# Path stage of a four-layer GNN kernel: accumulators opened with complete products and no closing ones, both roots before the third copy, one coefficient pass for two groups, a ring of 12 terms, first attribute load one group sooner

## What was changed

The opening products are complete groups of their own (`stop=True`); the path products add to what is there, and the eight closing products and their semaphore go. Both copying engines wait for the last path product. The root of the second group comes before the third copy of sums instead of the fifth, and VectorE computes scale and shift of both groups in one chain of six instructions on 128x8 instead of two chains on 128x4. The ring of terms goes from 8 to 12. The first attribute load waits for the gathered rows of group 0 instead of group 1.

```diff
+def norm_coefficients_pair(nc, v, norm, g):
+    y, half = (tile[:].rearrange("p a b -> p (a b)") for tile in (norm.scale, norm.half))
+    mean, var = (norm.mv[:].rearrange("p a b s -> p (a b) s")[:, :, s] for s in range(2))
+    v.wait_ge(norm.rooted, group_done(g + 1))
+    n = [0]
+    def link(ins):
+        n[0] += 1
+        ins.then_inc(norm.step, 1)
+        v.wait_ge(norm.step, g * 5 + n[0])
+    link(nc.vector.reciprocal(y, norm.root[:].rearrange("p a b -> p (a b)")))
+    finish_rsqrt(nc, link, y, half, var, LN_EPS)
+    nc.vector.scalar_tensor_tensor(norm.shift[:].rearrange("p a b -> p (a b)"), mean, -1.0, y, ALU.mult, ALU.mult).then_inc(norm.ready, 2)
+    v.sem_inc(norm.step, 5)
...
-TERMS = 8
+TERMS = 12
...
-                sp.wait_ge(gathered[1], GT * 16)
+                sp.wait_ge(gathered[0], GT * 16)
                 load_attr(0)
...
                     if batch:
                         v.wait_ge(summed, BT * batch)
+                    v.wait_ge(accumulated, PATHS * (batch + 1))
                     for n in range(4, 8):
-                        v.wait_ge(closed, 8 * batch + n + 1)
                         nc.vector.tensor_copy(o_bank(n), bank(n)).then_inc(taken_v, 1)
                     if batch + 2 < BATCHES:
                         statistics(2 * batch + 5)
-                        for g in (2 * batch + 4, 2 * batch + 5):
-                            norm_coefficients(nc, v, norm, g, g % 2, GT)
+                        norm_coefficients_pair(nc, v, norm, 2 * batch + 4)
...
+                    a.wait_ge(accumulated, PATHS * (batch + 1))
                     for n in range(4):
-                        a.wait_ge(closed, 8 * batch + n + 1)
                         nc.scalar.copy(o_bank(n), bank(n)).then_inc(taken_a, 1)
                     for k in range(BT):
                         col = batch * BT + k
-                        if k % GT == 0 and batch + 2 < BATCHES:
-                            g = 2 * batch + 4 + k // GT
+                        if k in (0, 2) and batch + 2 < BATCHES:
+                            g = 2 * batch + 4 + k // 2
                             norm_root(nc, a, norm, t, g, g % 2, GT)
...
-                        nc.tensor.matmul(bank(n), nothing_row[:, 0:P], nothing_row[:], start=True, stop=False)
+                        nc.tensor.matmul(bank(n), nothing_row[:, 0:P], nothing_row[:], start=True, stop=True)
...
-                        nc.tensor.matmul(total[:, DS(segment * (BT * EXT), BT * EXT)], t.ident[:], term[:, done % TERMS, :], start=False, stop=False).then_inc(accumulated, 1)
-                    for n in range(8):
-                        nc.tensor.matmul(bank(n), nothing_row[:, 0:P], nothing_row[:], start=False, stop=True).then_inc(closed, 1)
+                        nc.tensor.matmul(total[:, DS(segment * (BT * EXT), BT * EXT)], t.ident[:], term[:, done % TERMS, :], start=False, stop=True, skip_group_check=True).then_inc(accumulated, 1)
```

More of the change, by code:

```diff
@@ L1973, in path_products @@
         relued, multiplied, accumulated = sem("relued"), sem("multiplied"), sem("accumulated")
-        closed, taken_a, taken_v, widened, summed, copied = (sem(s) for s in ("closed", "taken_a", "taken_v", "widened", "summed", "copied"))
+        taken_a, taken_v, widened, summed, copied = (sem(s) for s in ("taken_a", "taken_v", "widened", "summed", "copied"))
         def bank(n):
```

## What the kernel has to compute

```python
def _L2_gnn_ref(x_nodes, x_edges, path_coeffs, src, dst, path_indices):
    # N_SEG = 16, EXTENT = 32, N_PATHS = 64
    x1 = x_nodes[src].reshape(-1, N_SEG, EXTENT)
    x2 = x_edges.reshape(-1, N_SEG, EXTENT)
    i1, i2, i3 = (path_indices[:, 0], path_indices[:, 1], path_indices[:, 2])
    contrib = path_coeffs[None, :, None] * x1[:, i1, :] * x2[:, i2, :]
    edge_out = jnp.zeros((x2.shape[0], N_SEG, EXTENT), x_nodes.dtype).at[:, i3, :].add(contrib)
    return jnp.zeros((n_nodes, OP_SIZE), x_nodes.dtype).at[dst].add(edge_out.reshape(-1, OP_SIZE))
...
h = jnp.maximum(_layernorm(x, axis=-1), 0.0)
x = x + _L2_gnn_ref(h, edge_attr_512, L2_gnn_path_coeffs, src, dst, L2_gnn_path_indices)
```

## The kernel as it stood

| what | value |
|---|---|
| median of three runs | 2929.21 us |
| the profiled execution's own time / its span | 2936.11 / 2934.2 us |
| mean granted clock of TensorE | 0.92 |
| TensorE busy, share of the span | 2505.1 us, 85% |
| VectorE busy, share of the span | 1883.1 us, 64% |
| path stage: first gather to first gather of the next stage | 2033.45 to 2303.97 us |
| opening products start, batches 1 to 4 | 2113.53, 2157.17, 2200.90, 2243.40 us |
| path products (128 passes of TensorE), third batch | 27.89 us |
| sums (16 passes of TensorE), batches 0 to 4 | 8.75, 9.47, 10.11, 8.59, 8.80 us |
| start to start of passes of the sums, second batch: early / late | 0.85 / 0.43 us |
| attribute loads of 2 MB: issue to landing, least / median / most | 8.2 / 13.3 / 18.5 us |

### Its profile

One profiled execution on the slowest core, in us unless ns is written; L12 is line 12 of the kernel. 1 busy time (PEld: TensorE's weight loads), 2 busy tenths in 40 slices (PEclk: granted clock), 3 DMA queues, 4 the chain that ended last, 5 costly groups with the idle time before them and its releaser, 6 DMA issues. The chain is left out here.

```text
span 2934.2 us, 38245 instructions
## 1 busy us (share of the span) xinstructions
PE 2505.1 (85%) x11495; PEld 1971.2 (67%) x11495; DVE 1883.1 (64%) x4253; ACT 1152.9 (39%) x1921; POOL 989.1 (34%) x964
## 2 busy tenths in 40 slices
PE   6759999998999997444999749996799499996998
PEld 3327888887888886421877517885567288885887
DVE  7566666665644555344888406775787366656887
ACT  2264444444433433346555421111222244433554
POOL 0242111104754002224322243232422467652444
PEclk8789999999999998567999879998899699997999
DMA  3287666665889766987776498996734568867774
GB/s 123 88 289 246 219 221 220 217 230 185 333 323 402 291 237 228 412 310 280 256 237 211 142 342 263 304 324 211 216 71 79 139 149 182 163 108 222 239 247 158
DMA packets 268918, 669.01 MB, mean 228 GB/s; under 512 B 29204, under 2 KB 32475, under 8 KB 255574
## 3 DMA queue, kind: packets, MB, share of 16 engines
q1 hardware_dynamic: 162186, 366.12, 35.2%
q0 software_dynamic: 65792, 178.28, 24.3%
q10 hardware_dynamic: 40800, 122.89, 10.9%
HBM read 382.56 MB, written 284.39 MB: 227 GB/s over the span
## 5 line engine op out<-in xcount | busy, mean ns | idle before, releaser
L154 PE MATMUL gcn_rps<-gcn_wh,gcn_al 128*128 128x512 f32 x632 | 251.6, 398 | 10.6 <-DVE gcn_al L1842 10.5
L154 PE MATMUL up_yps<-up_ah,up_wl 128*128 128x512 f32 (+1 forms) x640 | 248.5, 388 | 1.4 <-DVE up_al L1149 1.4
L154 PE MATMUL down_ps<-down_zh,pool_low 128*128 128x512 f32 (+1 forms) x640 | 246.8, 386 | 2.2 <-DVE down_zl L1595 2.2
L155 PE MATMUL gcn_rps<-gcn_wl,gcn_ah 128*128 128x512 f32 x632 | 247.2, 391 | 0.0
L156 PE MATMUL gcn_rps<-gcn_wh,gcn_ah 128*128 128x512 f32 x632 | 247.0, 391 | 0.0
L156 PE MATMUL up_yps<-up_ah,up_wh 128*128 128x512 f32 (+1 forms) x640 | 246.6, 385 | 0.0
L155 PE MATMUL up_yps<-up_al,up_wh 128*128 128x512 f32 (+1 forms) x640 | 246.6, 385 | 0.0
L155 PE MATMUL down_ps<-down_zl,pool_high 128*128 128x512 f32 (+1 forms) x640 | 246.5, 385 | 0.0
L156 PE MATMUL down_ps<-down_zh,pool_high 128*128 128x512 f32 (+1 forms) x640 | 246.5, 385 | 0.0
L1892 ACT CAST gcn_ah<-gcn_tps 128x512 fp32r<-128x512 f32 x158 | 84.5, 596 | 280.8 <-PE gcn_tps L1925 280.3
L1588 DVE CAST down_zh<-pool_z 128x512 fp32r<-128x512 f32 (+1 forms) x160 | 69.6, 438 | 187.1 <-PE down_ps L156 178.0
(11 more groups left out here) (412 smaller groups left out, 6346.8 us busy)
## 6 DMA issues: line engine op xcount, KB each, us to landing
y<-up_y ACTq DMA_DIRECT2D x38, 1024.0 KB, 4.1
pool_z<-y SPq DMA_DIRECT2D x19, 2048.0 KB, 11.7
sides<-down_const SPq DMA_DIRECT2D x20, 1024.0 KB, 12.9
seg_a<-gcnseg_out SPq DMA_DIRECT2D x20, 1024.0 KB, 6.8
up_x<-in_x SPq DMA_DIRECT2D x19, 1024.0 KB, 5.3
x<-up_x SPq DMA_DIRECT2D x19, 1024.0 KB
y<-down_y ACTq DMA_DIRECT2D x19, 1024.0 KB, 4.8
pool_z<-y SPq DMA_DIRECT2D x19, 1024.0 KB
```

The lines of the kernel that those rows point to most:

```text
L154: nc.tensor.matmul(out, wl, ah, start=first, stop=False)
L155: nc.tensor.matmul(out, wh, al, start=False, stop=False)
```

## A guess before measuring

TensorE's chain was taken to set the stage's end. Early load 4.5, missing closings 5 and smoother products 1.5 us summed to 11 us, all on the path: 2918 us, between 2909 and 2926.

## Timing with the edit

The edit hardly moved the run time (-0.37%).

| what | before | after |
|---|---|---|
| median, eight runs each | 2931.80 us (2924.87 to 2937.55) | 2919.55 us (2916.33 to 2923.08) |
| ratio, 95% interval | | 0.9963 (0.9952 to 0.9974) |
| the profiled execution's own time / its span | 2936.11 / 2934.2 us | 2923.08 / 2921.4 us |
| mean granted clock of TensorE | 0.920 | 0.924 |
| TensorE busy | 2505.1 us | 2489.8 us |

The ratio says 10.8 us, give or take 3.2. Of the 12.8 us between the two profiled spans 9.2 lie in the path stage; 2.9 lie ahead of it and 0.7 behind it, where the code is the same. In the eight traces of this study, whose code ahead of the stage does not differ, its first VectorE instruction starts anywhere between 2028.5 and 2038.3 us. So times of the stage are read from here on from that instruction (2033.15 us before, 2030.22 us after).

What follows compares the result with a forecast made beforehand.

Steps and rivals of the forecast that it cites:

- The closings: At each batch's end, without closing products both engines copy sooner: 1.2 us a batch, counted as 5 us over four batches.
- The condition: Batches 1 to 3 gain the same 1.2 us only if VectorE, which does statistics first, is early enough.
- Smoother path products: In the batches' path products, a larger lead of terms smooths them: about 1.5 us over four batches.
- batch 0 would gain nothing: At the end of batch 0 VectorE itself is late, so nothing is gained there.
- the early attributes: Ahead of batch 0, the first attribute load, issued 4.9 us sooner, lands nearly as much sooner, behind the rows: about 4.5 us.
- The strongest way to slower, the clock: After a longer pause all 16 sum passes stay at 0.85 us: five batches cost 24 us, time 2942 us; slower 0.04.

## Looking back

### Why the forecast held, and which of its terms did not

The kernel became faster by 0.37% (0.26% to 0.48%), or 12.2 us between the medians, where 11 us were forecast. In the traces 9.2 us of it lie in the path stage: 2.0 us at its start, 6.7 us between the first path product and the first sum of the five batches, 0.5 us in the rest of the stage. The remainder of the difference lies in stages whose code is the same, and whose length varies from run to run by more than that.

**Main cause.** Per batch TensorE waits, once the path products end, for eight bank copies; without closing products both copying engines can start at once, and with a longer lead VectorE is there to do so. The two bring more together than one by one. Taking the closings out alone left the kernel at 1.0 of its time before (0.9986 to 1.0014) and the way from the first path product to the sums 2.2 us shorter; all the rest without removing the closings made it 3.0 us shorter; together it was 6.7 us, 1.5 us more than the sum of the two. Each of these lengths is of one execution, and kernels that differ only in the first attribute load agree in it within 0.9 us. In time only the kernel with the closings alone taken out is set apart from the whole change by its interval.

**The closings: about 1.2 us in a batch where VectorE is ready.** Right: from the last path product to the sums it took 2.69 us in batches 2 to 4 instead of 3.87 to 3.96. The forecast counted four such batches, 5 us; measured were 4.2, since in batch 1 VectorE's statistics still held its copies up by 1.1 us and only 0.4 us came of it. The Trainium skill, "PSUM — Partial Sum Buffer", section "The four PSUM rules", states that the flag that ends an accumulation changes nothing in hardware, and that a partial sum may be read when the read is synchronised. By that rule the closings only held time, 1.89 us of TensorE a batch in the trace before; no run here shows the flag by itself.

**The condition: VectorE early enough by one root wait, one chain of coefficients and twelve terms.** Right that it is a condition, but it was met only in batch 2, with 0.66 us to spare, and missed in batch 1. Batch 3 does not need it: it has no statistics ahead of its copies, and gained 1.3 us with the closings taken out alone. With everything else in place, a ring of 8 lengthened the way to the sums by 3.05 us, and two chains with the late root by 2.9 us; with neither of the two it was 4.45 us longer (169.83 against 165.38). That last kernel also has the late attribute load, which by itself changed this way by only 0.4 us. Each alone brings about 1.5 us, both together 4.45. That the earlier start is worth little if the ring fills, and the larger ring if there is no time to fill it, is how these numbers read; the runs measured lengths and not how full the ring was.

**Smoother path products, 1.5 us over four batches.** Right for batches 1 to 4: 27.89 us in every one of them, against 28.30, 27.89, 28.29 and 28.69 before, 1.6 us. That batch 0 would gain nothing was wrong by 1.0 us: its sums came that much sooner behind its first product, and with a ring of 8 0.7 us of it was gone again.

**The step that failed: the early attributes, 4.5 us.** The forecast let the load land nearly 4.9 us sooner "still behind the rows". The first half came true: the load's last packet ended 4.8 us sooner, 21.5 us into the stage instead of 26.3. The second did not: the rows came last. Beside the early load the gather of group 1 arrived 17.4 us into the stage instead of 12.7, and ScalarE's relu of these rows, ready at 24.9 us instead of 20.2, released the first term. The start moved by 2.0 us. With only this wait put back, group 1 was again there at 12.8 us, and with half of the load early at 15.0; over seven traces, three late and four early, the first term moved by 2.15 us. The forecast had seen that the gathers were under way and gave their contention no price beyond 0.4 us. More than half of these rows' delay of 4.7 us was a standstill: for 2.5 us, beginning 2.4 us after the load's issue, the gather's queue moved next to nothing; its cause is open. (The forecast also took 2061.04 us for the first product; it is the first term on VectorE, and the product followed 0.7 us later.) The Trainium skill, "DMA: Bandwidth & Descriptors", section "Queues, rings and completion order", states that each DMA engine serves the queues that have work in turn, a packet at a time; the trace agrees only in part: in the last 4.8 us ahead of group 1's arrival both queues were at work side by side (53.2% and 49.8% of the engines' time), but in the 2.4 us ahead of them the load's queue held 92.3% and the gather's 0.0%, and whether the gather had packets ready then, no run shows.

So in the stage a start mis-sized by 2.5 us and 0.8 us less at the batches' ends were partly offset by about 1.0 us from shorter products and 0.5 us in the rest, 9.2 us instead of 11. That the measured time came out nearer to 11 us than the stage did is in part luck: misses in both directions partly cancelled, and the measured time also holds what other stages do from run to run.

**The strongest way to slower, the clock, did not come.** The pause ahead of the sums did grow, in the last batch from 2.04 us after the closings to 2.69 us, as forecast. But the sums' early passes ran at the lower clock before as well, and the later ones still recovered: all sums together took 44.8 us, against 45.7 before.

### What to carry to other kernels

Removing work from the engine that sets the pace gains only where the engine that it then waits for is early. Look at what stands right ahead of that engine's work, and whether it waited for anything. A deeper ring and an earlier start belong together: here either alone brought a third of what both brought. A load moved forward can hold up what is under way then, so price the transfer that comes last afterwards, not the one that was moved.

### What the runs showed of the hardware

A gather's queue can stand still behind the start of a large load. In each of eight traces the gather's queue moved next to nothing for 2.0 to 2.5 us, beginning 2.1 to 2.7 us after the first attribute load was issued, whether the load went out early or late, while the load's queue held over 90% of the engines' time (92.3% in the changed kernel).

The pause ahead of the sums does not alone decide their clock. In the changed kernel the granted clock was full in the 2.69 us ahead of the sums of batch 4 and lay at the lower of its two levels, 1.2 GHz, in most of their first 3.8 us (0.56 on average); these rows of the view by windows have the pause, the first and the last part of the sums (stretch, length, busy time of each engine, granted clock, DMA share, GB/s):

```profile
2262.40:2265.30 2.90, 0.21 (x2) 0.04 (x1) 2.48 (x4) 2.05 (x4) 0.00 (x0) 1.00 0.00 0
2265.30:2269.10 3.80, 3.80 (x5) 1.61 (x6) 0.00 (x0) 1.07 (x2) 1.33 (x1) 0.56 0.00 0
2269.10:2274.10 5.00, 4.99 (x12) 1.90 (x10) 0.00 (x0) 3.04 (x6) 4.09 (x4) 0.99 0.87 112
```

After the same pause of 2.69 us, behind path products of much the same length (28.21 us against 27.89), the sums of batch 3 in the kernel with a ring of 8 kept 2.4 GHz throughout:

```profile
2224.30:2226.30 2.00, 2.00 (x5) 1.02 (x6) 2.00 (x6) 0.60 (x2) 0.01 (x1) 1.00 0.00 0
2226.30:2228.30 2.00, 2.00 (x6) 0.82 (x5) 1.06 (x3) 1.46 (x3) 1.70 (x1) 1.00 0.00 0
2228.30:2231.40 3.10, 3.10 (x9) 1.15 (x8) 0.00 (x0) 2.05 (x4) 2.79 (x2) 1.00 0.98 111
```

The same 16 passes took 8.80 us there and 7.10 us here, and up to 10.16 us in other batches. It was the only one of 40 such blocks in the eight traces that took less than 8.5 us, and it hid, in the length of the stage, more than half of what the smaller ring cost. What decided it, no run shows.
